# A recommender's field-pair kernel: the first 512 rows in two passes of 256, and orders taken from one planned timeline

### What does this kernel compute?

```python
# ids [2048, 40]; 40 tables of rows of 64 f32; W [780, 64, 64]; all float32
e = stack([tbl_f[ids[:, f]] for f in range(40)], axis=1)          # [2048, 40, 64]
i_idx, j_idx = triu_indices(40, k=1)                              # 780 pairs of fields
viW = einsum('bpd,pde->bpe', e[:, i_idx], W)
z = einsum('bpe,bpe->bp', viW, e[:, j_idx])                       # [2048, 780]
h = concatenate([z, dense_ctx], axis=1)                           # + 16 dense columns
h = maximum(h @ W_top1 + b_top1, 0)                               # 796 -> 512
h = maximum(h @ W_top2 + b_top2, 0)                               # 512 -> 256
y = h @ W_top3                                                    # [2048, 1]
```

### Which lines change?

The first 512 rows become two passes of 256 rows, so that a pair has four gathers in these passes. There, one step holds two items side by side, each with 64-column weights and 256 columns of V in place of 32-column weights and 512 columns; a "red" step there has as many matmuls as before, of 256 columns. Each of the two passes streams the weights anew; the dense layers stay at 512 rows. All four engines' orders now come from one planned timeline: in the first three passes (two of 256, one of 512) the plan takes an a or a b unit as its inputs are there, while the later passes keep a fixed mixture. Gathers have no ties in the first three passes, and any two gathers have a tie, a sum or a memset of 128 elements between them. Cut to its core:

```diff
-SIZES = (512, 512, 512, 512)
-GROUPS = len(SIZES)
-GB = max(SIZES)
-FIRST_ROW = [sum(SIZES[:_g]) for _g in range(GROUPS)]
+GB = 512
+GROUPS = B // GB
+
+SIZES = (256, 256, 512, 512, 512)
+GROUP_OF = (0, 0, 1, 2, 3)
+PASSES = len(SIZES)
+FIRST_ROW = [0, *accumulate(SIZES)][:PASSES]
+COL0 = [_r % GB for _r in FIRST_ROW]
 TILES = [_s // P128 for _s in SIZES]
+TILE0 = [_c // P128 for _c in COL0]
+ITEMS = [GB // _s for _s in SIZES]
+OPENING = [GROUP_OF.index(_g) for _g in range(GROUPS)]
+CLOSING = [PASSES - 1 - GROUP_OF[::-1].index(_g) for _g in range(GROUPS)]
...
-RUN_PAIRS, TIES_US, RAMP_UNITS = 6, 62.0, 60
-MLP_APART = 10
...
+def a_units(p):
+
+    step = ITEMS[p]
+    return [("a", tuple(A_ITEMS[i:i + step])) for i in range(0, A_COUNT, step)]
+
+
+def b_units(p):
+    return [("b", k, TILE0[p] + t) for k in reversed(range(B_ROWS)) for t in range(TILES[p])]
+
...
+def quad_units(p, x):
+
+    if ITEMS[p] == 2:
+        return [A0[p] + x]
+    return [A0[p] + a for a in range(2 * x, min(2 * x + 2, A_COUNT))]
...
+GREEDY = (0, 1, 2)
+MLP_FIRST, MLP_APART = 8, 24
+B_FIRST, B_APART, B_POOL = 3, 1.86, 6
+GATHER_US, GATHER_RUN_US, PAUSE_US, POOL_SUM_US = 1.62, 1.25, 0.23, 3.9
...
+    def choices(self):
+
+        n = len(self.units)
+        if n == TOTAL:
+            return []
+        p = sum(n >= u for u in U0[1:])
+        a, b = len(self.a_at) - A0[p], len(self.b_at) - B0[p]
+        more_a, more_b = a < len(A_UNITS[p]), b < len(B_UNITS[p])
+        if p not in GREEDY:
+            if more_b and (a >= B_FIRST + B_APART * b or not more_a):
+                return [(p, B_UNITS[p][b], "pool" if (b + 1) % B_POOL == 0 else "act")]
+            return [(p, A_UNITS[p][a], None)]
+        out = [(p, A_UNITS[p][a], None)] if more_a else []
+        return out + ([(p, B_UNITS[p][b], "b")] if more_b else [])
...
+        for p, unit, by in self.choices():
+            now = max(free, self.unit_ready(p, unit))
+            if now >= NEVER:
+                continue
+            order = 2 if self.dve_load(now) < 1.3 else 4
+            if unit[0] == "b" and p in GREEDY:
+                by = "act" if self.act_load(now) < 4.5 else "dve"
+                a, b = len(self.a_at) - A0[p], len(self.b_at) - B0[p]
+                ahead = b / len(B_UNITS[p]) > a / len(A_UNITS[p])
+                order += 0.5 if ahead else -0.5
+                order += 0.8 if by == "dve" else 0
+            found.append((self.unit_ready(p, unit), order, ("main", p, unit, by)))
+        found = [f for f in found if f[0] < NEVER]
+        if not found:
+            return NEVER, None
+        now = max(free, min(f[0] for f in found))
+        order, ready, step = min(((f[1], f[0], f[2]) for f in found if f[0] <= now), key=lambda x: x[:2])
+        return now, step
...
+        m = self.pair_at
+        if m < PASSES * PAIRS:
+            p, r = divmod(m, PAIRS)
+            g = GROUP_OF[p]
+            ready = self.free["pool"]
+            before = tr_before(m)
+            if before:
+                ready = max(ready, self.tr.get(before - 1, NEVER))
+            if r == 0 and g > 1 and OPENING[g] == p:
+                ready = max(ready, self.mul.get(U0[OPENING[g - 1]] - 1, NEVER))
+            if g > 1:
+                ready = max(ready, self.due)
+            found.append((ready, ("gather", m)))
+        return min(found, key=lambda f: f[0], default=(NEVER, None))
...
+    def do_pool(self, now, step):
+        if step[0] == "sum":
+            self.sums[step[2]] = now + POOL_SUM_US
+            self.pool_owed.pop(0)
+            self.pool.append(("sum", step[2], None))
+            self.free["pool"] = now + POOL_SUM_US
+            return
+        m = step[1]
+        mark = None
+        if GROUP_OF[m // PAIRS] > 1:
+            done = [e for e in self.ends if e[0] <= now]
+            if done and done[-1][1:] != self.mark:
+                mark = self.mark = done[-1][1:]
+            self.due = max(self.due, now - 2 * GATHER_US) + GATHER_US
+        self.pool.append(("gather", m, mark))
+        self.pair_left -= 1
+        if self.pair_left == 0:
+            self.landed[m] = now + 2.8
+            self.pair_at += 1
+            if self.pair_at < PASSES * PAIRS:
+                self.pair_left = GATHERS[self.pair_at // PAIRS]
+        self.free["pool"] = now + GATHER_RUN_US + PAUSE_US
+
+    def run(self):
...
+PLAN = Timeline().run()
+PE_STEPS, ACT_STEPS, DVE_STEPS, POOL_STEPS = PLAN.pe, PLAN.act, PLAN.dve, PLAN.pool
+UNITS, A_AT, B_AT, B_BY = PLAN.units, PLAN.a_at, PLAN.b_at, PLAN.b_by
...
-            for m in range(GROUPS * PAIRS):
-                g, r = divmod(m, PAIRS)
-                if r == 0 and g > 1:
-                    pool.wait_ge(mul_done, U0[g - 1])
-                wait(pool, tr_done, tr_before(m))
-                for t in range(TILES[g]):
-                    for f in range(2):
-                        while m >= RUN_PAIRS and summed < len(POOL_SUMS) and POOL_SUMS[summed][1] <= issued:
-                            row_sums(POOL_SUMS[summed][0])
-                            summed += 1
-                        issued += m >= RUN_PAIRS
-                        mark = next(marks) if m >= RUN_PAIRS else None
-                        if mark:
-                            kind, count = mark
-                            pool.wait_ge({"main": main_done, "red": red_done, "mlp": mlp_done}[kind], count)
-                        elif (m, t, f) > (0, 0, 0):
-                            rests += 1
-                            pool.memset(rest[:, :] if m >= PAIRS else rest[:, :P128], 0.0).then_inc(rested, 1)
-                            pool.wait_ge(rested, rests)
-                        field = 2 * (PAIRS - 1 - r) + f
-                        pool.indirect_dma_start(
-                            out=natural_rows(m, t)[:, D * f:D * f + D], out_offset=None, in_=tables[field][:, :],
-                            in_offset=bass.IndirectOffsetOnAxis(
-                                ap=idx[:, FIRST_ROW[g] // P128 + t, field:field + 1], axis=0),
-                        ).then_inc(landed(m), 16)
...
+                if mark:
+                    engine, count = mark
+                    pool.wait_ge({"main": main_done, "red": red_done, "mlp": mlp_done}[engine], count)
+                elif behind:
+                    rests += 1
+                    pool.memset(rest[:, :], 0.0).then_inc(rested, 1)
+                    pool.wait_ge(rested, rests)
+                behind = True
...
+                    for item, to in columns(q, unit):
+                        c, at = PLAN.w_of[x][item]
+                        pe.wait_ge(wf_loaded[c % W_SLOTS], 16 * (c // W_SLOTS + 1))
+                        width = 32 * ITEMS[q]
+                        for lo in range(0, P128, width):
+                            out = slice(lo, lo + width)
+                            for b in range(2):
+                                rows = slice(D * b, D * b + D)
+                                bank, pair = b, item[1]
+                                if item[0] == "d":
+                                    bank = int(b == lo // D)
+                                    pair += 2 * bank + b
+                                last = pe.matmul(Ups[out, slot, bank, to:to + size],
+                                                 wf[rows, c % W_SLOTS, at + lo:at + lo + width],
+                                                 V[rows, v_slot(g, pair), COL0[q]:COL0[q] + size],
+                                                 start=True, stop=True)
                     last.then_inc(main_done, 1)
...
+                    items = [(A_ITEMS[i], units[(i - 2 * x) * len(units) // 2] if len(units) > 1 else units[0])
+                             for i in range(2 * x, min(2 * x + 2, A_COUNT))]
+                    for strip in range(2 * len(items)):
+                        item, a = items[strip // 2]
+                        to = dict(columns(q, A_UNITS[q][a - A0[q]]))[item]
                         out = slice(32 * strip, 32 * strip + 32)
                         for h in range(2):
                             rows = slice(D * h, D * h + D)
-                            to = at if part else at + PART_ENDS[0] * h
-                            last = pe.matmul(Zps[out, h, :size], sel[rows, 31 - to:63 - to],
-                                             P[rows, a % P_SLOTS, strip % 2, :size],
+                            row = at if part else at + PART_ENDS[0] * h
+                            last = pe.matmul(Zps[out, h, :size], sel[rows, 31 - row:63 - row],
+                                             P[rows, a % P_SLOTS, strip % 2, to:to + size],
                                              start=at == 0, stop=strip_ends(x, strip))
                     last.then_inc(red_done, 1)
...
```

More of the change, by code:

```diff
@@ L4 @@
 from contextlib import ExitStack
+from itertools import accumulate
 B, F, D, DENSE = 2048, 40, 64, 16
@@ L18 @@
 B_PAIRS = 2 * B_ROWS * 2 * JP
[L21 to L64, removed]
-    return out
```

(261 more changed lines are left out.)

570 lines of the change are left out of this document (371 added, 199 removed).

### Where does the old version spend its time?

The page is one execution under the profiler, slowest core; times in us unless marked ns, Lnnn a source line. Parts: engine busy times, 40 slices in busy tenths (PEclk is TensorE's granted clock), DMA queues, the critical chain, the costliest instruction groups (busy, mean ns, idle before and its releaser), DMA issues.

```text
span 1208.2 us, 45492 instructions
## 1 busy us (share of the span) xinstructions
PE 1120.4 (93%) x17376; PEld 405.3 (34%) x17376; DVE 924.3 (77%) x801; ACT 928.2 (77%) x6893; POOL 738.6 (61%) x934
## 2 busy tenths in 40 slices
PE   0468899999999999999999999989999999999999
PEld 0112333333333333333343333323333333333333
DVE  0258899999975778999977579979986657989970
ACT  0158878988666789999957588989967777999971
POOL 7887776555577766766757656746666666642100
PEclk9888999999999999999999999989999999999999
DMA  4122222332322213223222123213231212322100
GB/s 173 24 70 66 69 79 67 90 76 58 90 61 65 65 43 88 65 67 100 74 65 79 51 62 79 74 44 101 65 87 43 77 50 61 89 57 68 53 18 0
DMA packets 34200, 81.81 MB, mean 68 GB/s; under 512 B 12144, under 2 KB 12672, under 8 KB 33856
## 3 DMA queue, kind: packets, MB, share of 16 engines
q1 hardware_dynamic: 13472, 57.88, 15.3%
q0 software_dynamic: 20480, 21.01, 9.0%
q10 hardware_dynamic: 32, 0.01, 0.0%
HBM read 78.84 MB, written 0.01 MB: 65 GB/s over the span
## 4 chain that ended last, share of the span: by engine, by line
PE 63%; ACT 19%; DVE 6%; issue 6%; POOL 5%; DMA 0%; ACTq 0%; DVEq 0%
PE Ups L762 26%; ACT PB L599 16%; PE Zps L782 13%; PE Ups L755 11%; PE Ups L804 8%; DVE P L698 3%; POOL VN L579 3%; DVE PB L687 3%; PE Ups L741 2%; PE Ups L811 2%; ACT P L618 1%; POOL stage L579 1%; ACT V L611 1%; POOL rest L576 1%; DVE zB L669 1%
## 5 line engine op out<-in xcount | busy, mean ns | idle before, releaser
L599 ACT ACTIVATE PB<-PB 128x64 f32<-128x64 f32 x3344 | 801.0, 243 | 85.8 <-DVE PB L687 82.7
L698 DVE TENSOR_TENSOR P<-Ups,V 128x1024 f32<-128x1024 f32 x504 | 600.4, 1218 | 204.8 <-PE Ups L762 201.9
L579 POOL DMA_INDIRECT stage<-tbl,idx x512 | 483.7, 945 | 263.4 <-PE Ups L762 90.5
L599 ACT ACTIVATION_READ_ACCUMULATOR PB<-PB 128x1 f32 x3344 | 632.3, 189 | 0.0
L762 PE MATMUL Ups<-V,wf 64*32 64x512 f32 x8384 | 545.7, 603 | 22.8 <-ACT V L611 14.4
L687 DVE TENSOR_TENSOR PB<-Ups,VN 128x1024 f32<-128x1024 f32 x256 | 312.0, 1220 | 40.5 <-PE Ups L755 33.9
L755 PE MATMUL Ups<-wf,V 64*32 64x512 f32 x4096 | 277.4, 598 | 9.2 <-ACT V L611 7.6
L782 PE MATMUL Zps<-P,sel 64*32 64x512 f32 x4192 | 285.1, 595 | 0.0
L762 PEld LDWEIGHTS Ups<-V,wf 64*32 64x32 f32 x8384 | 153.6, 108 | 308.7 <-issue 184.3
L579 POOL DMA_INDIRECT VN<-tbl,idx x128 | 121.1, 946 | 73.4 <-PE Ups L762 30.3
L556 POOL TENSOR_TENSOR PB<-PB 128x512 f32<-128x512 f32 (+4 forms) x160 | 97.5, 610 | 71.9 <-DVE PB L687 61.1
(11 more groups left out here) (25 smaller groups left out, 135.3 us busy)
## 6 DMA issues: line engine op xcount, KB each, us to landing
wf<-w_units SPq DMA_DIRECT2D x84, 640.0 KB
stage<-tbl,idx POOLq DMA_INDIRECT x512
VN<-tbl,idx POOLq DMA_INDIRECT x128
w1s<-w SPq DMA_DIRECT2D x1, 1792.0 KB, 10.9
w2s<-w SPq DMA_DIRECT2D x1, 512.0 KB, 11.7
idx<-ids SPq DMA_DIRECT2D x1, 320.0 KB, 2.9
z<-dense_t SPq DMA_DIRECT2D x4, 32.0 KB, 3.6
y<-z ACTq DMA_DIRECT2D x4, 2.0 KB
```

Of the source, the lines that this page charges most:

```text
L579: pool.indirect_dma_start(out=natural_rows(m, t)[:, D * f:D * f + D], out_offset=None, in_=tables[field][:, :], in_offset=bass.IndirectOff ...
L599: last = act.activation(p, p, ACT.Copy, accum_out=zB[:, t, at:at + 1])
L698: dve.tensor_tensor(p, Ups[:, slot, :, :rows], v, ALU.mult).then_inc(mul_done, 1)
```

### How fast was the old version?

| | us |
|---|---|
| median of three runs (lowest to highest) | 1207.18 (1206.89 to 1207.95) |
| the profiled execution, its span | 1210.01, 1208.2 |
| TensorE matmul busy | 1120.4 (93%) |
| ScalarE busy | 928.2 (77%) |
| VectorE busy | 924.3 (77%) |
| GpSimd busy | 738.6 (61%) |

### What happened to the run time?

The edit saved 0.75% of the run time.

| | us |
|---|---|
| before, median of 10 runs | 1207.92 (1206.89 to 1209.98) |
| after, median of 9 runs | 1198.46 (1197.62 to 1201.43) |
| ratio, 95% interval | 0.9925 (0.9915 to 0.9935) |
| after: the profiled execution, its span | 1199.91, 1197.7 |

Faster by 9.5 us, where 26 were forecast; the time lies near the upper end of the stated range, 1164 to 1200.

The account below looks back on a forecast made before the run. TensorE was taken to bound the kernel once it has work, lacking gathered rows in the first 240 us. The sum 1207 - 27 - 4 + 7 gave 1183, with ready-first orders 1181 us; range 1164 to 1200, 8 chances in 10.

Parts of the forecast that it names:

- finer reds: In the 256-row passes, smaller sums by a selection matrix were to add some 2 us.
- The step that failed: TensorE's steps in the 256-row passes: only 5 us for 20 more transposition steps and copies and 2 us for finer reds added.
- the starved stretch: First 240 us, TensorE short of gathered rows: half the length with 256-row passes, 27 us of idle time gone.
- the second pass starve: Second 256-row pass: its first pairs have landed when the first pass is done, so no second starvation was expected.
- the low clock: Granted clock of 0.83 in the thin early stretch was to last a shorter time, worth 4 us more.
- the strongest way to the other side: 256-column reds last as long as 512-column ones: 70 us added, perhaps 20 hidden, about 1231 us; slower overall given 0.10.
- the ready-first orders: Taking units as they become ready may give a little more, moving the forecast from 1183 to 1181 us.
- The 5 us for transpositions: 20 more transposition steps and copies, an estimated 0.25 us each, add 5 us.

### Why was the prediction wrong in size?

The forecast was 1181 us; the kernel took 1198.46 against 1207.92 before, a gain of 9.5 us where 26 were expected. Its sum took off 27 us of TensorE's idle time, 4 us of low clock and 2 us for orders that take what is ready, and put on 5 us of transpositions and 2 us of finer reds.

**The main cause: changes of the array's tile shape.** In the first 512 rows the change gives the a steps (weights times V) 64-column weights, while the reds (the sums by a selection matrix) and the b steps (rows on the partitions) between them keep 32-column weights. At each border the next step's weights are not loaded ahead, and TensorE loses about 0.17 us: an a step is followed after 1.02 us in place of 0.86, a half-size red after 0.57 to 0.60 in place of 0.43. There are 98 stretches of 64 columns in the plan, and the 161 borders to and from 32-column products seen in the trace cost 27.6 us, where the same places lose 7.5 us with 32 columns throughout. With 32-column weights put back there and nothing else changed, the kernel took 1181.79 us, 16.7 less. With the 64-column steps kept but grouped into 50 stretches, it took 1184.73; the same grouping with 32 columns took 1181.43, so grouping helps only where the shapes differ. With 64-column weights in the third pass as well, it took 1218.67. The Trainium skill states the rule in TensorEngine Tiling (Array Packing), Key Properties: a change of tiling mode drains the engine. These runs agree, with 0.17 us at a border.

**The step that failed: that TensorE's steps would last as long as before, but for 2 us of finer reds.** The sum had a term for 20 more transpositions and one for finer reds, and none for the new shape of the weights, though the diff showed it plainly: that cost was put at nothing, without a reason. The columns to stream are the same in both shapes, but next to steps of the other shape an a step took 1.02 us in place of 0.86, and with 32 columns put back the kernel was 16.7 us faster. The trace of before already held the price of such a border: transposes use the whole array (`128*128`), and a step ahead of one held it off longer (start, length, line; L755 is a b step, L741 a transpose).

```profile
269.34 1.07 PE L755 MATMUL Ups<-wf,V 64*32 64x512 f32 x16
270.34 0.66 PE L741 MATMUL Ups<-ident,VN 128*128 128x128 f32 x4
```

Here the b step is followed after 1.00 us and not 0.86: 0.14 us for a change of shape, which is also the median of 62 such places after 120 us. Times two for each of the plan's 98 stretches, this would have put 27 us on the other side of the sum.

**That the starved stretch halves: right.** Gathers start every 1.44 us before and after, a pair needs four in place of eight, and TensorE's idle time in the first 240 us fell from 65.3 to 34.7 us, by 30.5; 27 was the forecast. With the first 512 rows in one pass again under the new orders, it was 70.4 us and the kernel took 1204.52. Nor did the second pass starve, as foreseen: after, from 90 to 300 us TensorE was busy for 29.8 to 30.0 us of every 30.

**That the low clock lasts a shorter time: right in kind.** Before, the mean granted clock was 0.82 to 0.84 in three windows of 30 us from 30 to 120 us; after, 0.83 in the first of them and 1.00 in the next. TensorE was busy for 28.9 of 30 us in that next window, against 18.9 before. The 4 us put on it was not measured by itself. The window from 60 to 90 us before, and then after (length, busy us and instructions of TensorE, its weight loads, VectorE, ScalarE and GpSimd, granted clock, DMA share, GB/s):

```profile
60.00:90.00 30.00, 18.94 (x244) 5.60 (x236) 16.82 (x16) 16.81 (x122) 23.89 (x38) 0.82 0.27 70
```

```profile
60.00:90.00 30.00, 28.94 (x566) 14.28 (x562) 28.28 (x26) 23.50 (x177) 24.29 (x42) 1.00 0.40 114
```

**That reds of 256 columns might be held by issue or weight loading, the strongest way to the other side: wrong.** With 32-column weights the reds are followed after 0.43 to 0.44 us, half of the 0.86 of a full red. Their number cost nothing there; their neighbours of another shape did. The price named for this way, 70 us, was also too high: it took a full red at its length of 1.07 us, while the next step starts after 0.86, which makes 57.

**That the ready-first orders give a little more: right.** By themselves, with the first 512 rows in one pass, they took the kernel to 1204.52 us, 4.7 less than before in the same comparison.

The rest of the sum held: with 32 columns throughout, the split and the planned orders together came to 1181.79 us, beside the forecast of 1181. That it fits within 1 us is in part luck, as the terms do not fit one by one: the orders gave 4.7 us in place of 2, and the split 22.7 in place of 24. The 5 us for transpositions had no row behind it. By the starts, a transposition of four tiles took 0.58 us and 0.14 at its border before, one of two tiles 0.37 and 0.17 after; 40 of these against 20 of those make about 7 us, an estimate.

### To carry to other kernels

Before giving a matmul another tile shape, look at what runs before and after it: equal streaming time is not equal step time when the shapes alternate. Read the price from start to start at a border that the kernel already has, such as the one to a transpose, and multiply by the number of borders. Where two shapes must mix, group the steps of one shape; with the same steps, that was worth 13.7 us here.

### What did the hardware show?

Not expected: a border between 64x64 and 64x32 tiles cost about 0.17 us in each direction (median 0.164 and 0.166 us), and no weights were loaded ahead across it, while between steps of one shape the loads ran 0.21 us ahead behind matmuls of 256 columns and 0.43 behind those of 512. Within a stretch of one shape the 64x64 steps kept the pace of the 64x32 ones, 0.86 us. And twice as many 64x32 matmuls of 256 columns, with twice as many weight loads, cost next to nothing: the next step started 0.43 to 0.44 us after a red of 256 columns, half of the 0.86 after one of 512.
